# A fused adapter and FFN kernel: the dense tail rewritten, residuals in the d buffer

**Profile.** The page is one execution under the profiler, slowest core; times in us unless marked ns, Lnnn a source line. Parts: engine busy times, 40 slices in busy tenths (PEclk is TensorE's granted clock), DMA queues, the critical chain, the costliest instruction groups (busy, mean ns, idle before and its releaser), DMA issues.

```text
span 1331.7 us, 20663 instructions
## 1 busy us (share of the span) xinstructions
PE 1305.8 (98%) x6897; PEld 1115.7 (84%) x6897; DVE 742.6 (56%) x1426; ACT 559.0 (42%) x1044; POOL 232.2 (17%) x256
## 2 busy tenths in 40 slices
PE   6999999999999999999999999999999999999898
PEld 5788888888888888888888888888888888888776
DVE  4556455654466455664466455664466455552776
ACT  3444434553354434553354434553354434442211
POOL 4122111221122111231122211231121111210000
PEclk9999999999999999999999999999999999999999
DMA  4564334533454344533454344533454333530776
GB/s 151 173 194 131 93 120 133 161 100 100 128 175 128 93 119 134 157 103 101 129 173 127 91 124 134 151 110 100 128 171 113 88 110 113 175 102 20 260 254 205
DMA packets 131095, 178.92 MB, mean 134 GB/s; under 512 B 50541, under 2 KB 67566, under 8 KB 128814
## 3 DMA queue, kind: packets, MB, share of 16 engines
q1 hardware_dynamic: 120238, 149.81, 37.1%
q0 software_dynamic: 10752, 27.80, 7.0%
HBM read 152.38 MB, written 25.17 MB: 133 GB/s over the span
## 4 chain that ended last, share of the span: by engine, by line
PE 91%; DMA 4%; DVE 2%; issue 1%; ACT 1%; SPq 0%; POOL 0%; DVEq 0%; ACTq 0%; POOLq 0%
PE bank L1138 29%; PE bank L1139 28%; PE bank L1140 28%; DMA ag_raw<-d_scratch 1%; PE bank L1155 1%; PE bank L1219 1%; PE bank L1156 1%; DMA d_raw<-d_scratch 1%; DVE s L1110 1%; PE bank L1232 1%; DVE x_lo L853 1%; DMA out_cols<-w_raw 1%; ACT x_hi L695 1%; PE bank L1299 1%; PE bank L1221 1%
## 5 line engine op out<-in xcount | busy, mean ns | idle before, releaser
L629 POOL DMA_INDIRECT b_raw<-b_gu,lora_now x176 | 169.0, 960 | 933.1 <-DVE bup_lo L853 880.6
L1138 PE MATMUL bank<-act_hi,wdown_hi 128*128 128x512 f32 x352 | 141.6, 402 | 0.0
L1138 PE MATMUL bank<-x_hi,wgate_hi 128*128 128x512 f32 x352 | 139.4, 396 | 0.0
L1138 PE MATMUL bank<-x_hi,wup_hi 128*128 128x512 f32 x352 | 138.4, 393 | 0.0
L1139 PE MATMUL bank<-act_lo,wdown_hi 128*128 128x512 f32 x352 | 137.6, 391 | 0.0
L1139 PE MATMUL bank<-x_lo,wup_hi 128*128 128x512 f32 x352 | 137.6, 391 | 0.0
L1139 PE MATMUL bank<-x_lo,wgate_hi 128*128 128x512 f32 x352 | 137.6, 391 | 0.0
L1140 PE MATMUL bank<-act_hi,wdown_lo 128*128 128x512 f32 x352 | 137.3, 390 | 0.0
L1140 PE MATMUL bank<-x_hi,wgate_lo 128*128 128x512 f32 x352 | 137.2, 390 | 0.0
L1140 PE MATMUL bank<-x_hi,wup_lo 128*128 128x512 f32 x352 | 137.0, 389 | 0.0
L853 DVE TENSOR_TENSOR wgate_lo<-w_raw,wgate_hi 128x512 fp32r<-128x512 f32 x88 | 60.9, 692 | 126.1 <-ACT wgate_hi L695 126.1
(11 more groups left out here) (236 smaller groups left out, 3173.5 us busy)
## 6 DMA issues: line engine op xcount, KB each, us to landing
w_raw<-w SPq DMA_DIRECT2D x264, 256.0 KB, 2.7
x_raw<-x_rows SPq DMA_DIRECT2D x32, 256.0 KB, 2.7
ag_raw<-a_gu SPq DMA_DIRECT2D x128, 64.0 KB
d_scratch<-d_raw SPq DMA_DIRECT2D x8, 1024.0 KB, 4.8
res<-x_cols SPq DMA_DIRECT2D x30, 256.0 KB, 3.1
x_scratch<-res SPq DMA_DIRECT2D x30, 256.0 KB, 2.2
ad_raw<-a_dn SPq DMA_DIRECT2D x128, 48.0 KB, 1.8
w_raw<-x_scratch SPq DMA_DIRECT2D x24, 256.0 KB, 3.4
```

Source lines behind the costliest of these rows:

```text
L629: nc.gpsimd.indirect_dma_start(b_raw[:, a, w, :], None, b_gu, bass.IndirectOffsetOnAxis(lora_now[:, rows.par, w:w + 1], 0), element_offset ...
L1138: nc.tensor.matmul(out, w[0], x[0], start=first, stop=False, skip_group_check=True)
```

**Starting point.**

| | before |
|---|---|
| median of 3 runs | 1332.49 us |
| the profiled execution, its own time | 1333.4 us |
| span of the profile | 1331.7 us |
| TensorE busy | 1305.8 us, 98% |
| VectorE busy | 742.6 us, 56% |
| ScalarE busy | 559.0 us, 42% |
| GpSimd busy | 232.2 us, 17% |
| moved by DMA | 178.92 MB, mean 134 GB/s |

**Task.**

```python
def _L1_ffn_ref(input, weight, bias, centroids, assignments):
    x = input.reshape(-1, shape[-1])
    dots = jax.nn.softmax(x @ centroids.T / TEMPERATURE, axis=-1)   # 64 clusters
    hits = dots > THRESHOLD                                         # 0.01
    query_sel = jnp.any(hits, axis=1)
    cluster_sel = jnp.any(hits, axis=0)
    row_sel = cluster_sel[assignments]
    dense = x @ weight.T + bias
    out = jnp.where(query_sel[:, None] & row_sel[None, :], dense, 0)
    return out.reshape(*shape[:-1], -1)

# reference():
x = x + L0_ffn(L0_cond(x))                # x1 in the kernel
x = x + L1_ffn(L1_cond(x))                # d = L1_cond(x), then the dense layer
```

**Patch.** The query selection (`query_sel`) is no longer computed: with 64 clusters the greatest softmax value of a query is at least 1/64, above the threshold of 0.01. The tail's output is one VectorE operation for each bank; the bias is multiplied by the row selection once and added to x1 by ScalarE. d is loaded to three places and x1 to twelve; the first loads start in the steps of the last tile. The first dense product of the tile at home runs as a step of the seam. The last tile's d isn't stored. The residuals of a tile are loaded into the d buffer, all four at once, instead of into two places of their own. In the `lora` step the loops over k and over windows change places.

```diff
+    else:
+        yield "dense_home", 0, t        # seam_steps, after "cluster"
...
-        y_buf = [w_raw[:, a, q, :] for a in range(2) for q in range(3)] + [ad_flat[:, 0:N], ad_flat[:, N:2 * N]]
+        y_places = [x_raw[:, 0, :], x_raw[:, 1, :], hw[:], y_extra[:, 0, :],
+                    w_raw[:, 1, 1, :], w_raw[:, 1, 2, :], ad_flat[:, 0:N], ad_flat[:, N:2 * N],
+                    b_raw[:, 0].rearrange("p w n -> p (w n)"), b_raw[:, 1].rearrange("p w n -> p (w n)"),
+                    y_extra[:, 1, :], s[:, 0, :]]
+        evac = [s[:, 1, :], ranks[:, 1, :]]
+        order = [0, TILES - 1, *range(1, TILES - 1)]
+        d_in.append(w_raw[:].rearrange("p a q n -> p (a q n)")[:, 0:KD * N])
+        d_home = [d_in[h] for h in (0, 0, 2, 1, 0, 2, 1)]
...
         def dense_bank(q, m):
-            if q.first():
+            if q == 0:
                 return (p_gate, p_up, p_rank, p_d[0])[m]
-            return ((p_up, p_rank, p_d[0], p_gate), (p_d[1], p_d[2], p_d[3], p_gate))[q.par][m]
+            return ((p_up, p_rank, p_d[0], spare), (p_d[1], p_d[2], p_d[3], p_gate))[q % 2][m]
...
# SyncE
             def load_res(t, m):
-                sp.dma_start(res_place(t, m), x_cols_t[m, :, tokens(t)]).then_inc(in_res[m % 2], 16)
+                sp.dma_start(d_raw[:, m, :], x_cols_t[m, :, tokens(t)]).then_inc(in_res[m], 16)
+            def early_loads(j):
+                if j == 5:
+                    sp.wait_ge(lo["hw"], TILES)
+                    sp.wait_ge(lo["x"], BLK * TILES)
+                    for q in range(2):
+                        sp.wait_ge(out_x1[q], 16 * 2 * TILES)
+                    for m in outputs_of(0):
+                        load_x1(0, m)
+                else:
+                    sp.wait_ge(lo["dense"], 1)
+                    sp.wait_ge(out_d, 16 * TILES)
+                    load_d(1)
...
+                    if step == "up" and j == 7 and t.next().exists():
+                        sp.wait_ge(lo["bd"], t.count(1, 1))
+                        for m in range(KD):
+                            load_res(t.next(), m)
...
+                    if step == "gate" and j in (5, 9) and not t.next().exists():
+                        early_loads(j)
-                    if step == "final":
+                    if step == "final" and t.next().exists():
...
+            for w in ("wg", "wu", "wd", "ad"):
+                sp.wait_ge(lo[w], FC * TILES)
+            load_d(2)
+            for m in range(KD):
+                load_x1(1, m)
             sp.wait_ge(lo["d"], TILES + 1)
+            load_d(3)
+            sp.wait_ge(lo["dense"], 2)
+            load_d(4)
+            sp.wait_ge(pe["rows"], 1)
+            for m in range(KD):
+                load_x1(2, m)
+            sp.wait_ge(lo["dense"], 3)
+            load_d(5)
+            for q in range(TILES):
+                store_y(q)
+                if q == 2:
+                    sp.wait_ge(lo["dense"], 4)
+                    load_d(6)
+                if 1 <= q < TILES - 2:
+                    for m in outputs_of(q - 1):
+                        sp.wait_ge(out_y[y_slot(q - 1, m)], 16 * ((q - 1) // 3 + 1))
+                        load_x1(q + 2, m)
...
# ScalarE
+                    elif step == "dense" and j >= 2:
+                        act.wait_ge(pe["dense"], j - 1)
+                        act.wait_ge(lo["act"], FC * TILES)
+                        copy(evac[j - 2], dense_bank(0, j - 2)[:]).then_inc(evacuated, 1)
...
-            def copy_hits(q):
-                act.wait_ge(pe["hits"], q.count(1, 1))
-                copy(ranks[:, q.par, :], spare[:]).then_inc(hits_copied, 1)
+            def add_bias(q):
+                for m in outputs_of(q):
+                    b = y_slot(q, m)
+                    act.wait_ge(in_x1[b], 16 * (q // 3 + 1))
+                    nc.scalar.activation(y_places[b], y_places[b], ACT.Identity, bias=row_bias[:, m:m + 1])\
+                        .then_inc(y_ready, 1)
...
# VectorE
-            def spread_hits(t):
-                nc.vector.tensor_copy(
-                    hit_spread, hit[:, bass.ds(t.count(BLK, 0), BLK)].unsqueeze(2).to_broadcast([P, BLK, P]))\
-                    .then_inc(hits_spread, 1)
...
-                    nc.vector.scalar_tensor_tensor(s[:, m % 2, :], dense_bank(q, m)[:], bias1[:, m:m + 1],
-                                                   ranks[:, q.par, :], ALU.add, ALU.mult).then_inc(dense_free, 1)
-                    dve.wait_ge(dense_free, q.count(KD, m + 1))
-                    dve.wait_ge(in_x1[b], 16 * q.fill())
-                    nc.vector.scalar_tensor_tensor(y_buf[b], s[:, m % 2, :], row_sel[:, m:m + 1], y_buf[b],
-                                                   ALU.mult, ALU.add).then_inc(y_made, 1)
...
+            rest(1)
             dve.wait_ge(pe["best"], 1)
...
+            rest(2)
             dve.wait_ge(pe["rows"], 1)
             nc.vector.tensor_copy(row_sel, spare[:, 0:KD]).then_inc(rows_ready, 1)
+            nc.vector.tensor_tensor(row_bias, spare[:, 0:KD], bias1[:], ALU.mult).then_inc(rows_ready, 1)
+            dve.wait_ge(rows_ready, 2)
...
+                    dve.wait_ge(y_ready, KD * q + n + 1)
+                    nc.vector.scalar_tensor_tensor(y, dense_out, row_sel[:, m:m + 1], y, ALU.mult, ALU.add)\
+                        .then_inc(y_made, 1)
...
# TensorE
                 elif step == "lora":
-                    for v in range(NW):
-                        for k in range(KD):
-                            if j == 0 and v == 0:
-                                ten.wait_ge(lo["x1"], t.count(KD, k + 1))
+                    for k in range(KD):
+                        if j == 0:
+                            ten.wait_ge(lo["x1"], t.count(KD, k + 1))
+                        for v in range(NW):
...
-            def hits(q):
-                ten.wait_ge(hits_spread, q.count(1, 1))
-                wait(ten, hits_copied, q.count(1, 0))
-                for b in range(BLK):
-                    mm = nc.tensor.matmul(spare[:, b * P:(b + 1) * P], hit_spread[:, b, :], ident_r,
-                                          start=True, stop=True)
-                mm.then_inc(pe["hits"], 1)
...
+            for q in range(2, TILES):
+                ten.wait_ge(lo["dense"], order[q] + 1)
                 for m in range(KD):
+                    if q == 2 and m == 0:
+                        ten.wait_ge(evacuated, 2)
+                    elif q == 2 and m == KD - 1:
+                        ten.wait_ge(rows_ready, 2)
+                    elif q == 2:
+                        ten.wait_ge(y_made, m)
                     else:
+                        ten.wait_ge(y_made, KD * (q - 2) + m + 1)
+                    dense(q, m)
```

More of the change, by code:

```diff
@@ L304, in adaln_ffn_kernel @@
         in_mix = [sem(f"in_mix{a}") for a in range(2)]
-        in_res = [sem(f"in_res{a}") for a in range(2)]
+        in_res = [sem(f"in_res{m}") for m in range(KD)]
         out_x1 = [sem(f"out_x1{a}") for a in range(2)]
@@ L310, in adaln_ffn_kernel @@
         in_ffn, in_assign = sem("in_ffn"), sem("in_assign")
-        in_d = [sem(f"in_d{a}") for a in range(2)]
-        in_x1 = [sem(f"in_x1{a}") for a in range(2 * KD)]
-        out_y = [sem(f"out_y{a}") for a in range(2 * KD)]
+        in_d = [sem(f"in_d{a}") for a in range(3)]
+        in_x1 = [sem(f"in_x1{a}") for a in range(3 * KD)]
+        out_y = [sem(f"out_y{a}") for a in range(3 * KD)]
         pe = {q: sem("pe_" + q) for q in ("gate", "up", "down", "cond", "router", "turn", "probs", "expand", "h",
-                                          "base", "lora", "final", "cluster", "cl_turn", "dense", "hits", "best",
+                                          "base", "lora", "final", "cluster", "cl_turn", "dense", "best",
                                           "rows")}
@@ L393, in mix_part @@
             return hw_hi[:, 0:2 * P] if t.first() and j % 2 else mix_parts[:]
[L395 to L401, removed]
         def xc_place(x, h):
@@ L485, in serve @@
                         sp.dma_start(x1_dram[bass.ds(t.index(), 1), j].rearrange("o p n -> p (o n)"),
[L486 to L498, removed]
+                                     d_raw[:, j, :]).then_inc(out_x1[j % 2], 16)
+                    if step == "up" and j == 7 and t.next().exists():
+                        sp.wait_ge(lo["bd"], t.count(1, 1))
+                        for m in range(KD):
+                            load_res(t.next(), m)
                     if step == "prep_ffn":
@@ L551, in _ @@
             serve(body_steps(Tile(0, TILES - 1), None))
[L554 to L575, removed]
-            sp.wait_ge(lo["d"], TILES + 1)
[L577 to L601, removed]
+            def store_y(q):
+                for n, m in enumerate(outputs_of(q)):
+                    b = y_slot(q, m)
+                    sp.wait_ge(y_made, KD * q + n + 1)
+                    sp.dma_start(out[m * P:(m + 1) * P, order[q] * N:(order[q] + 1) * N], y_places[b])\
```

(126 more changed lines are left out.)

69 lines of the change are left out of this document (39 added, 30 removed).

**Predicted.** The prediction took TensorE to bound the kernel, 98% of the span. Its terms, 3.8 + 5 - 1.5 + 0.7 + 1 = 9.0 us saved, led from 1332.5 to 1323.5 us, range 1319.5 to 1329.

**Effect.** The edit saved 1.1% of the run time.

| | before | after |
|---|---|---|
| median | 1332.08 us (4 runs, 1330.57 to 1335.09) | 1317.41 us (4 runs, 1316.8 to 1318.24) |
| ratio | | 0.9888, 95% interval 0.9869 to 0.9906 |
| the profiled execution, its own time | 1333.4 us | 1317.84 us |
| span of the profile | 1331.7 us | 1316.1 us |

What follows compares the result with a forecast made beforehand.

Steps and rivals of the forecast that it cites:

- What bounds the kernel, and which savings count: Whole kernel: TensorE bounds it, 98% of the span; savings count only in its work, waits or what follows its last matmul.
- 3.8 us for the spreading of the query hits: Dense tail: removing 32 small matmuls, eight groups of four at about 0.4 us each, saves 3.8 us.
- I take 5 us of the 7 as gone: Dense tail: five loads started earlier and a third place remove 5 us of TensorE's about 7 us of waits.
- a new wait of 1.5 us: Third dense tile: its first reused bank needs row selection, bias step and one VectorE operation, costing about 1.5 us.
- most were waits behind a late 1 MB load: Dense tail: most of TensorE's waits, about 7 us in all, were put down to late 1 MB loads.
- the five early loads: Dense tail: five loads start earlier, in the last tile's gate steps and once weight buffers are free; behind the 5 us.
- VectorE's halved output work frees nothing further, since it has slack: Dense tail: one output operation per bank in place of two saves nothing beyond the 0.7 us after the last matmul.
- 0.7 us for the operation behind the last matmul: End of the tail: one operation of 0.75 us before the store in place of two saves 0.7 us.
- 1 us for the residuals and the LoRA loops: Each tile: residuals in the d buffer and the turned LoRA loop save a few tenths at best, 1 us in all.
- The way to end slower: Base step waits about 0.8 us for residuals in seven later tiles; tail keeps 7 us of waits, adds 4: 1337 us.

**Why the prediction was wrong.**

The main cause of the measured outcome is that every wait of TensorE in the dense tail but one of 0.2 us is gone: eight waits, shown as 6.8 us and worth 8.9 us with the restart behind each, in the two profiled executions. Their spans lie 15.6 us apart, and the rest is the time of the hit matmuls (3.7 us), one operation behind the last matmul (0.75 us) and 2.3 us ahead of the tail, mainly from the turned LoRA loops: with these alone the kernel took 1329.62 us against 1332.28. The medians lie 14.7 us apart (1332.08 and 1317.41 us).

**What bounds the kernel, and which savings count: right.** TensorE, and only its work, its waits and what follows its last matmul. After the change 98% of the chain of waits is TensorE.

**3.8 us for the spreading of the query hits: near the 3.7 us of the matmuls, by another way than the one given.** The prediction named about 0.4 us for a group of four, and eight of these are 3.2 us; a group costs 0.46 us by the distance of the turns with and without it (11.34 and 10.88 us). As a separate edit the removal gave only 3.0 us (1329.26 against 1332.28): the waits for the low part of d were 3.2 us with it as well, and the clock fell behind the longest.

**"I take 5 us of the 7 as gone", less a new wait of 1.5 us: the step that failed, 3.5 us where 8.9 us went.** It failed in three places.

- The price of a wait was read from the idle column. At a wait shown as 0.88 us the matmuls behind it came 1.15 us later than without it. Eight waits hide 2.1 us so.
- The remaining waits were put down to late loads ("most were waits behind a late 1 MB load") and not looked at one by one, though each has a release of its own in the trace. Only three were, 1.51, 0.16 and 0.63 us, 2.3 us of the 6.8: 1 MB of d, free to go at 1267.08 us and issued at 1277.86, behind stores and reloads. With those loads alone issued early the turns ran 11.34 us apart with no wait from the fifth on. The two of 1.02 and 0.25 us hung on the row selection and the hits. The one of 0.88 us was VectorE's queue. The one of 1.53 us was a bank that only an output could free; ScalarE now copies it out at 1229.56 us. The one of 0.78 us, for a copy by ScalarE, is filled by the first product of the tile at home, now placed there.
- The new wait never came. VectorE's timeline of the changed kernel:

```profile
1244.75 2.27 DVE L877 TENSOR_TENSOR x_lo<-w_raw,x_hi 128x2048 fp32r<-128x2048 f32 x1
...
1248.22 0.75 DVE L1138 SCALAR_TENSOR_TENSOR hw<-bank,ad_raw,hw 128x512 f32<-128x512 f32 x1 [0.89 <-ACT hw L859]
```

The 2.3 us subtraction was taken to follow the matmuls of the row selection; its tile lay in the third place early, it began 1.3 us ahead of them and ended as they did. The first output was done at 1248.97 us, and the product of the third turn that needs its bank begins behind twelve matmuls from 1246.99 on, at about 1249.7.

Part of the distance is chance of the execution. The kernel with nothing but the LoRA loops turned has the tail of before, and in its profile the three waits for late loads and the one of 1.02 us are missing, with the loads where they were; its tail took 94.5 us, a fall of the clock among them, and that of before 97.4. So the five early loads, the reason that the prediction gave for its 5 us, are the part whose worth is least sure: alone they brought 1.5 us by the medians (1330.76 against 1332.28), which the interval doesn't tell from nothing.

**"VectorE's halved output work frees nothing further, since it has slack": wrong for the kernel before, and it would have been seen.** VectorE's 56% is an average over the span; in the window from 1260 to 1270 us, which the prediction quoted for its transfers, it was busy 9.80 of 10 us. Without hits and with early loads TensorE still stood 2.1 us for a subtraction behind 20 output operations, and with one output operation that wait went. The time saved rose only from 7.4 to 8.7 us by that, a step within the noise, as a bank wait grew from 1.1 to 2.1 us. In the new tail either would do: with every output done twice the kernel took 1318.36 us against 1317.41, and its only wait there is the one of 0.2 us; two subtractions now run ahead of the first output. The Trainium skill, in "Perfetto Trace Analysis", section "Optimization Strategy", says that a kernel can have several regimes, in which the most contended engine differs; this trace agrees as far as VectorE goes, 56% busy over the span and 98% in that window.

**0.7 us for the operation behind the last matmul: right, 0.75 us.**

**1 us for the residuals and the LoRA loops: too small, 2.3 us in the profiles, and 2.7 us (0.7 to 4.3) with the loops alone.** The price of a lowered clock was missing: before, the first tile's step ran at 0.52 of the clock from 50 to 52 us and at 0.62 from 52 to 54, behind 1.7 us of waits in four pieces. That fall is chance too: with the loops unturned it came in three executions out of five, and the loops are worth 1.2 to 1.6 us without it and 2.4 to 2.8 with it, by the distances in single executions. For the residuals 0.4 us is left, not tested.

**The way to end slower, residual loads that hold up the base step and more waits in the tail: none of it came.** The changed kernel's list of TensorE's waits up to 1200 us has no wait for residuals, and from 1200 us on only the one of 0.2 us.

**Not settled.** No run has the eight banks or the early first loads alone. That the freed bank saves its wait is read from the traces: it is the last sizeable one in the kernel with no hits, early d loads and one output operation (1323.2 us), and it isn't in the changed kernel. The terms close there: from the first cluster product to the end these two took 88.9 and 84.1 us, and the 4.8 us between are the waits of 2.1 and 0.8 us, their restarts (0.5 us) and the fall of the clock (1.6 us), 4.9 us by the rounded terms. Why the same load went out 8.4 us after its place was free and took 8.3 us in one execution, and 10.8 and 9.5 us in another, stays open.

**What to carry to other kernels.**

Where an engine is nearly full, go through its waits one by one, ask of each what releases it, and price it by the distance of the starts around it, not by its idle time. Look at more than one execution before a small wait is given a price: the same tail had eight waits in one and four in another. Where one engine issues loads and stores, a load stands behind every wait of the stores ahead of it: issue the load where its place comes free. Taking out one of several links can lengthen the next wait (without the hits the one for the low part of d grew from 0.88 to 2.0 us; with one output operation the one for the bank from 1.1 to 2.1), and the load of an engine is to be read in the stage, not over the span.

**What was not expected of the hardware.**

The clock falls behind some gaps of 1.5 to 2.1 us, and not every time. In the windows of before and of the kernel with early d loads alone, behind the same wait of 1.53 us for the same bank: before, the clock is 1.00 from 1250 to 1256 us; in the other it is 0.50 from 1250 to 1252 and 0.64 from 1252 to 1254. With the LoRA loops turned it fell behind that wait too (0.50 from 1248 to 1250 us, 0.74 from 1250 to 1252), and in the kernel with one output operation behind one of 2.1 us (0.77, 0.50 and 0.88 in three windows of 2 us). The two levels are 1.2 and 2.4 GHz, and values between are windows that hold both. The price can be read from the starts: from the first to the twelfth matmul behind the wait it is 2.67 us before, 3.99 us with the early d loads, 4.21 us with the loops turned and 4.18 us with one output operation, so a fall cost 1.3 to 1.6 us. The worth of a removed wait of this size is its own length, 0.27 us of restart and, at times, such a fall. The 26 runs of before on one chip lie between 1329.65 and 1337.34 us, the four of after between 1316.8 and 1318.24 us; how much of that spread is the clock and how much the late loads isn't shown. The Trainium skill, in "Perfetto Trace Analysis", section "Matmul Optimizations", asks for matmuls back to back, as the engine scales its power with its use, and for all eight PSUM banks; the traces agree, for the changed kernel does both and has no window of the tail below 1.00 until its last matmul.
